# Scores of the first 128 queries in the second attention layer: three products of rounded halves in place of one float32 matmul

## What was changed

In every step, the scores of the first 128 queries are computed for each of the four heads from the split halves: three float32r matmuls of 128x128 by 128x128 in place of one float32 matmul. The halves are tiles that the scores of the other 128 queries already read, and the waits ahead of the matmuls are the same.

```diff
                 if not first:
                     pe.wait_ge(pT_lo, 3 * m)
                 for h in range(HG):
-                    mm = pe.matmul(bank[:, SQ0, h * P:(h + 1) * P], q32[:, h, 0:P], k32[:, 0:P], start=True, stop=True)
+                    mm = product(pe, bank[:, SQ0, h * P:(h + 1) * P], halves(q, slice(None), h, slice(0, P)),
+                                 halves(k, slice(None), slice(0, P)))
                 mm.then_inc(s_done, 1)
                 for h in range(HG):
                     mm = product(pe, bank[:, S0 + h // 2, h % 2 * S:(h % 2 + 1) * S],
```

## The computation

```python
def _L1_attn_ref(x, wq, wk, wv, wo):
    ...
    q = q * cos + _rotate_half(q) * sin
    k = k * cos + _rotate_half(k) * sin
    k = jnp.repeat(k, rep, axis=1)
    v = jnp.repeat(v, rep, axis=1)
    scores = jnp.einsum('bhtd,bhsd->bhts', q, k) * (1.0 / np.sqrt(HD))
    mask = jnp.tril(jnp.ones((T, T), dtype=bool))
    scores = jnp.where(mask, scores, -jnp.inf)
    att = jax.nn.softmax(scores, axis=-1)
    out = jnp.einsum('bhts,bhsd->bhtd', att, v)
    out = out.transpose(0, 2, 1, 3).reshape(B, T, H * HD)
    return out @ wo
```

## Where the time went without the edit

| what | before |
|---|---|
| median time of 3 runs | 2238.28 us |
| the profiled execution, its own time | 2234.42 us |
| its span in the trace | 2232.6 us |
| TensorE matmul (PE) busy | 2133.5 us, 96% |
| TensorE weight loads (PEld) busy | 1872.2 us, 84% |
| VectorE (DVE) busy | 1513.9 us, 68% |
| ScalarE (ACT) busy | 1094.5 us, 49% |
| GpSimd (POOL) busy | 796.4 us, 36% |
| float32 score matmuls of line 1357 | 512 records, median 275 ns, starts from 572.4 to 1831.5 us |

### Profiler output for the unedited kernel

The page is one execution under the profiler, slowest core; times in us unless marked ns, Lnnn a source line. Parts: engine busy times, 40 slices in busy tenths (PEclk is TensorE's granted clock), DMA queues, the critical chain, the costliest instruction groups (busy, mean ns, idle before and its releaser), DMA issues. The chain is left out here.

```text
span 2232.6 us, 44997 instructions
## 1 busy us (share of the span) xinstructions
PE 2133.5 (96%) x14656; PEld 1872.2 (84%) x14656; DVE 1513.9 (68%) x4831; ACT 1094.5 (49%) x2782; POOL 796.4 (36%) x623
## 2 busy tenths in 40 slices
PE   5799999988799999999999999999999998999998
PEld 4577777767699999999999999999999986888886
DVE  5466666665677777777778777777777886333336
ACT  4887788784444444445434445344444443222222
POOL 1554434423433434434434335334344335101011
PEclk7899999999899999999999999999999999999999
DMA  2100111121700000000000000001000000000002
GB/s 90 58 22 29 47 47 47 38 76 39 297 0 19 30 0 19 28 0 19 28 0 19 28 0 19 28 0 47 0 0 19 0 0 29 25 23 28 19 19 75
DMA packets 19833, 73.05 MB, mean 33 GB/s; under 512 B 2625, under 2 KB 3137, under 8 KB 17601
## 3 DMA queue, kind: packets, MB, share of 16 engines
q1 hardware_dynamic: 19776, 72.36, 9.0%
HBM read 55.57 MB, written 16.78 MB: 32 GB/s over the span
## 5 line engine op out<-in xcount | busy, mean ns | idle before, releaser
L1484 ACT ACTIVATE a_q_hi<-kept_rows 128x512 fp32r<-128x512 f32 x128 | 81.2, 634 | 401.8 <-POOL kept_rows L1289 399.7
L1470 ACT ACTIVATE kept_rows<-kept_rows,a_nmax 128x128 f32<-128x128 f32 (+1 forms) x512 | 227.0, 444 | 64.5 <-DVE a_nmax L1557 63.6
L26 PE MATMUL bank<-a_XT_hi,kept_Wq_lo 128*128 (+1 forms) x896 | 250.3, 279 | 0.0
L25 PE MATMUL bank<-a_XT_lo,kept_Wq_hi 128*128 (+1 forms) x896 | 250.1, 279 | 0.0
L24 PE MATMUL bank<-a_XT_hi,kept_Wq_hi 128*128 (+1 forms) x896 | 250.1, 279 | 0.0
L859 DVE CUSTOM_DVE_ANT_0 l_p<-bank,kept_mask 128x256 f32<-128x256 f32 (+1 forms) x512 | 152.1, 353 | 140.9 <-issue 86.3
L1289 POOL TENSOR_TENSOR kept_rows<-kept_rows,a_tmp 128x512 f32<-128x512 f32 x127 | 164.3, 1294 | 190.4 <-DVE a_tmp L1577 190.4
L24 PE MATMUL bank<-a_Wo_hi,a_o_hi 128*128 128x512 f32 x512 | 205.6, 402 | 1.1 <-DVE a_o_lo L1535 1.1
L1679 POOL TENSOR_TENSOR a_k<-a_k,a_tmp 128x256 f32<-128x256 f32 x64 | 47.1, 736 | 441.1 <-DVE a_tmp L1577 441.1
L26 PE MATMUL bank<-a_Wo_hi,a_o_lo 128*128 128x512 f32 x512 | 200.1, 391 | 0.0
L25 PE MATMUL bank<-a_Wo_lo,a_o_hi 128*128 128x512 f32 x512 | 199.3, 389 | 0.0
(11 more groups left out here) (273 smaller groups left out, 6572.4 us busy)
## 6 DMA issues: line engine op xcount, KB each, us to landing
kept_stage<-w_attn SPq DMA_DIRECT2D x7, 1536.0 KB, 6.1
kept_stage<-w_attn SPq DMA_DIRECT2D x8, 1024.0 KB, 4.8
kept_raw<-w_ffn SPq DMA_DIRECT2D x8, 513.0 KB, 3.5
kept_rows<-xT SPq DMA_DIRECT2D x8, 512.0 KB, 5.5
l_X<-x SPq DMA_DIRECT2D x8, 512.0 KB, 3.8
x<-l_X SPq DMA_DIRECT2D x16, 256.0 KB, 2.0
x2T_hi<-kept_stage SPq DMA_DIRECT2D x8, 512.0 KB, 4.2
x2T_lo<-kept_stage SPq DMA_DIRECT2D x8, 512.0 KB, 5.0
```

Source lines behind the costliest of these rows:

```text
L25: pe.matmul(out, w[0], x[1], start=False, stop=False)
L26: return pe.matmul(out, w[1], x[0], start=False, stop=last)
L1470: act.activation(t, t, ACT.Exp, bias=nmax[:, j:j + 1], scale=-1.0, accum_out=rsum[:, j:j + 1]).then_inc(exp_done, 1)
```

## Measured

Change in run time: +1.1%.

The changed kernel takes 2261.47 us (median of 4 runs, 2259.92 to 2262.88); the kernel before takes 2236.56 us (4 runs, 2234.48 to 2238.34). The ratio is 1.0112 with a 95% interval of 1.0094 to 1.0129: slower by about 25 us.

A forecast was written before the change was run, and what follows sets the result against it. The prediction took TensorE to set the pace: 1.32 us added less 0.90 us removed gives 0.42 us more a step, 27 us in 64 steps, hence 2264 us, with a range of 2246 to 2275.

The forecast's parts named there:

- TensorE bounds the kernel there: In 12 us of steps TensorE's matmul row is busy 12.00 us, so time added reaches the end almost whole, 64 times.
- What is removed: Per step, eight passes of the four float32 score matmuls go: 0.90 us, or 0.112 us a pass.
- what is added: Per step, twelve 128-column float32r matmuls, each with its own weight load, at 0.11 us: 1.32 us.
- the weight load and not the streaming is the limit: For the twelve new score matmuls, the weight load sets the likeliest pace, 0.11 us; streaming alone would take about 0.06 us.
- The rival: Score matmuls stream at 0.06 us, 0.72 us a step, saving 12 us: 2227 us; faster by over 0.2% had chance 0.10.
- The milder case: The twelve score matmuls run at the float32r transposes' 0.092 us: 1.10 us, 0.20 more a step, 13 us in all.
- no wait goes away: Halves were already awaited ahead of the same line; VectorE and ScalarE have room for scores half a microsecond later.

## Afterwards

### Why the prediction was right

**Main cause.** The change put twelve float32r matmuls of 128 columns a step where eight passes of four float32 matmuls had stood, and each of the twelve costs the 0.112 us that a pass had cost, because the load of its own 128x128 four-byte weights takes that long. TensorE sets the pace, so the four more cost some 0.45 us in each of 64 steps: 1.34 us of weight loads where there had been 0.89 us. Leaving out one of the three products, which brings the count back to eight and keeps all else of the change, gave 2234.71 us against 2235.08 us for the kernel before. That a float32 pass had cost the same 0.112 us is read from the trace; what limits that pass was not tried.

**That TensorE bounds the kernel there: right.** Before and after, its matmul row is busy for all 12.00 us of a 12 us stretch of steps, at the full granted clock. An ordinary step grew by 0.41 to 0.45 us, and the price of four matmuls is 0.448 us. The 63 steps between the first and the last grew from 1259.8 to 1287.9 us, 0.446 us each; that this average comes so close is partly luck, since seven steps gave back some 3 us of waiting and the second step of the traced execution lost some 2.8 us to a wait for GpSimd and a lower granted clock.

**What is removed, 0.90 us a step, and what is added, 1.32 us: right in the difference.** The prediction took 0.112 us for a float32 pass and 0.11 us for the new matmul; the trace after shows 0.112 us. Its 27 us stand against 25 us by the medians and 28.5 us by the two profiled spans. The starts of the weight loads give both terms most plainly; here the load behind the eight of the float32 matmuls (the first of those began at 1409.86), then the first of the twelve new loads and the load behind them:

```profile
1410.75 0.19 PEld L24 LDWEIGHTS bank<-a_k_hi,a_q_hi 128*128 128x128 f32 x1
```

```profile
1410.51 0.19 PEld L24 LDWEIGHTS bank<-a_k_hi,a_q_hi 128*128 128x128 f32 x1
...
1411.85 0.19 PEld L24 LDWEIGHTS bank<-a_k_hi,a_q_hi 128*128 128x128 f32 x1
```

Eight loads took 0.89 us, twelve take 1.34 us: 0.45 us more, against 0.42 in the prediction. (The prediction read the old loads from a merged row of 0.97 us, which holds the tail of the last load; from their starts they are 0.111 us each.) Read from the starts of matmuls, as the prediction did, the new term is 1.42 us and not 1.32 (1410.54 to 1412.08, less 0.12). But the new matmuls begin 0.14 us after the value transposes ahead of them (1410.40 to 1410.54), where the float32 ones began 0.21 us after (1409.75 to 1409.96), so most of that 0.10 us drops out of the difference.

**That the weight load and not the streaming is the limit: right, and it was only inferred.** The trace before gave loads and matmuls at the same pace, which cannot tell which waits for which. The runs can: with half of the streamed columns the time stayed at 2262.43 us and a matmul at 0.112 us; with half of the weight columns it fell to 2227.43 us and 0.060 us; with two-byte operands of the same shape to 2223.98 us and 0.057 us, the load's record from 0.19 to 0.10 us.

The Trainium skill, page "TensorE: Matmul & The Clock Gate", section "LDWEIGHTS (loading the stationary operand)", gives a load time in ns of the weight columns divided by 1.2; an estimate from it is 107 ns for 128 columns and 53 ns for 64. The float32r matmuls here come close, 0.112 and 0.060 us each, though with 64 weight columns the pace is also that of streaming, so it bounds the load only from above. The section "Weight-path perf modes" of that page says that loads of 128 columns of types other than float32 are sped up, measured at about twice; the bfloat16 run agrees (0.057 us a matmul against 0.112, 0.10 us a load record against 0.19). The float32r loads show no such gain: their record lasts as long as that of the float32 loads, 0.19 us.

**The rival, that the loads hide and the matmuls stream at 0.06 us (2227 us): it fell, but its price was real.** It gave twelve matmuls half of the time of a 256-column one each, 12 us less than before in all. The two runs in which the load did shrink reached that pace and ended 7.7 us (2227.43, half of the weight columns) and 11.5 us (2223.98, two-byte operands) under the kernel before.

**The milder case, 0.092 us a matmul and 13 us in all: it did not come.** It was taken from float32r transposes, which were no model for these matmuls: the record of their weight load lasts 0.14 us and not 0.19. Why the transposes ran at 0.092 us and the half-width matmuls, with loads as long, at 0.060 us was not tried.

**That no wait goes away: wrong, by some 3 us.** TensorE's wait for GpSimd's split of a new group's weights shrank from 3.4 to 0.2 us (us in total, times, longest us; before, then after):

```profile
PE bank L24 <- POOL kept_Wv_lo L1283: 3.4, 7, 0.5
```

```profile
PE bank L24 <- POOL kept_Wv_lo L1283: 0.2, 1, 0.2
```

Longer steps leave GpSimd more time for it, and some 3 us of the work added were given back. With a quarter of the weight loads (keys as weights, three matmuls of 512 columns, 2224.09 us) the same wait came back with 4.7 us.

### What to carry to other kernels

Before a four-byte matmul is split into products of halves, count weight loads and not columns: for the float32r matmuls of 128 and of 64 columns here the load of 128 weight columns was the price, 0.112 us, and a float32 matmul has two such loads where three products have three. If several narrow products share an operand, making the shared one the weights and streaming the others together turns the count around (3 loads for the same 1536 columns: 2224.09 us in place of 2261.47, though that run left its result blocks transposed, and what putting them right costs was not measured). To see which of the two limits a row of matmuls, halve the streamed columns in one run and the weight columns in another; the trace alone, where both rows showed the same pace, did not tell.

### What the runs showed of the hardware that was not expected

- Reading only the upper two bytes of the same tiles, with a step of four bytes, halved the price of a matmul of this shape: 0.057 us in place of 0.112 us, and 0.10 us in place of 0.19 us for a load.
- A 64-column matmul of four-byte operands starts only 0.02 to 0.03 us after its load has begun (1409.87 to 1409.89, 1409.98 to 1410.01), a 128-column one 0.06 us after; the distance from load to load is 0.11 us in both. The weight load's record of 0.19 us is thus longer than the time by which loads follow each other, and its duration is no measure of the pace.
